# TensorE turns a tile only once the store of ten tiles back has landed

### What does this kernel compute?

```python
x = x + ga * attention(layernorm(x) * (1 + ca) + sa)
h = layernorm(x) * (1 + cb) + sb
assignments = argmax(h @ router_w)            # one expert of 14 for each of 8192 tokens
hid = gelu(h @ w1[e] + b1[e])                 # 128 -> 256
moe = (hid @ w2[e] + b2[e]) * weights         # 256 -> 128
x = x + gb * moe
```

### Which lines change?

Before the turn of tile j, from tile 10 on, TensorE also waits until the store of tile j-10 has landed. Nothing else is different: the slots, the loads, the stores and their own waits stay.

```diff
@@ -62,6 +62,7 @@
 AT_W1, AT_W2, AT_OUT = 2, 4, 5
 MAP_TURNED = 9
 BUFS = 4
+AHEAD = 10
 W1X = F + FH
 
 X_LATE = 12
@@ -1070,6 +1071,8 @@
                 if j == MAP_TURNED:
                     turn_map()
                 if in_range(j):
+                    if j >= AHEAD:
+                        pe.wait_ge(out_stored[(j - AHEAD) % SLOTS], 16 * ((j - AHEAD) // SLOTS) + 16)
                     turn_tile(j)
                 if PRIMED <= j - AT_W1 < NT:
                     expand(j - AT_W1)
```

### What does the profiler show before the change?

One profiled execution on the slowest core, in us unless ns is written; L12 is line 12 of the kernel. 1 busy time (PEld: TensorE's weight loads), 2 busy tenths in 40 slices (PEclk: granted clock), 3 DMA queues, 4 the chain that ended last, 5 costly groups with the idle time before them and its releaser, 6 DMA issues.

```text
span 625.7 us, 11858 instructions
## 1 busy us (share of the span) xinstructions
PE 478.5 (76%) x2531; PEld 266.8 (43%) x2531; DVE 558.6 (89%) x1430; ACT 542.7 (87%) x2310; POOL 497.6 (80%) x655
## 2 busy tenths in 40 slices
PE   5457877887787788887887887887776969988770
PEld 2123433333343343343333443333333649887760
DVE  6899999999999999999999999999999787887770
ACT  2599999999999999999999999999999646766650
POOL 4466777988899898999898989889977664777774
PEclk9555567556556755556556556556655588999995
DMA  6365454544554445454445555555552126666630
GB/s 192 107 188 140 135 136 135 153 144 153 153 156 145 149 144 152 142 145 136 144 136 143 155 155 173 186 167 157 151 158 102 52 88 194 193 191 196 189 123 0
DMA packets 75432, 91.66 MB, mean 146 GB/s; under 512 B 12925, under 2 KB 59043, under 8 KB 75359
## 3 DMA queue, kind: packets, MB, share of 16 engines
q1 hardware_dynamic: 66826, 72.93, 40.3%
q0 software_dynamic: 6560, 16.83, 7.2%
q10 hardware_dynamic: 1976, 1.15, 0.7%
HBM read 58.41 MB, written 33.29 MB: 147 GB/s over the span
## 4 chain that ended last, share of the span: by engine, by line
ACT 63%; DVE 14%; PE 7%; issue 6%; DMA 5%; POOL 2%; ACTq 1%; POOLq 0%; DVEq 0%; SPq 0%
ACT scores L785 61%; DVE neg_max L1218 5%; DMA out_dram<-out_room,ids_s 3%; PE scores L1052 2%; PE scores L1061 2%; POOL out_dram L761 2%; DMA x_s<-table 2%; DVE bn L1147 1%; PE scores L1044 1%; DVE w_e L1670 1%; DVE y_biased_s L1675 1%; DVE y_gated_s L1683 1%; DVE out_room L1689 1%; DVE h_t L1204 0%; ACTq L489 0%
## 5 line engine op out<-in xcount | busy, mean ns | idle before, releaser
L785 ACT ACTIVATE scores<-scores,neg_max 128x256 f32<-128x256 f32 x1024 | 467.0, 706 | 10.6 <-DVE neg_max L1218 10.4
L785 ACT ACTIVATION_READ_ACCUMULATOR scores<-scores,neg_max 128x1 f32 x1024 | 398.3, 467 | 0.0
L1218 DVE TENSOR_REDUCE neg_max<-scores 128x4 f32<-128x1024 f32 x256 | 308.6, 1208 | 4.8 <-PE scores L916 4.3
L916 PE MATMUL scores<-k_stack,q_stack 64*128 64x256 bf16 x1024 | 149.8, 392 | 68.6 <-ACT scores L785 59.5
L916 PEld LDWEIGHTS scores<-k_stack,q_stack 64*128 64x128 bf16 x1024 | 33.9, 106 | 153.1 <-ACT scores L785 113.6
L761 POOL DMA_INDIRECT out_dram<-out_room,ids_s x65 | 66.4, 1021 | 19.8 <-issue 15.8
L710 POOL DMA_INDIRECT table<-rows,place_i x64 | 66.0, 1032 | 19.9 <-issue 17.7
L817 ACT ACTIVATE hid<-scores,w_e 128x128 f32<-128x128 f32 x154 | 48.1, 364 | 19.5 <-PE scores L1052 19.3
L1052 PE MATMUL scores<-x_t,w_e 128*128 128x128 f32 x308 | 49.8, 286 | 1.4 <-ACT x_t L810 0.9
L944 PE MATMUL side_a<-w_gated,opt_t 128*128 128x128 f32 x128 | 49.8, 492 | 0.0
L651 POOL TENSOR_SCALAR xhat<-x_s,mv,rstd 128x128 f32<-128x128 f32 x62 | 49.0, 798 | 0.4 <-POOL rstd L642 0.4
(11 more groups left out here) (178 smaller groups left out, 854.6 us busy)
## 6 DMA issues: line engine op xcount, KB each, us to landing
x_s<-table SPq DMA_DIRECT2D x77, 192.5 KB, 2.7
q_stack<-parts_dram SPq DMA_DIRECT2D x192, 64.0 KB, 2.8
parts_dram<-parts SPq DMA_DIRECT2D x31, 384.0 KB
k_stack<-parts_dram SPq DMA_DIRECT2D x186, 64.0 KB, 2.2
mod_b<-mod_rows SPq DMA_DIRECT2D x32, 256.0 KB, 4.4
x_s<-in_x_dram SPq DMA_DIRECT2D x13, 256.0 KB, 5.1
w1x_s<-in_w1x_dram SPq DMA_DIRECT2D x7, 258.0 KB, 4.4
w_s<-in_w_dram SPq DMA_DIRECT2D x7, 256.0 KB, 4.4
```

The costliest lines, as they stand in the source:

```text
L785: last = act.activation(buf[:, k * L:k * L + L], buf[:, k * L:k * L + L], ACT.Exp, bias=neg_max[:, p, n:n + 1], accum_out=exp_sum[:, p, n: ...
L916: last = pe.matmul(scores[:, c, at:at + L], q_stack[p][r, g + j, t * P:t * P + P], k_stack[p][r, g + j, :], start=True, stop=True)
L1218: dve.tensor_reduce(to, scores[:, (PAIRS * b.n + i) % RING, :].rearrange("p (e j m) -> p e j m", e=2, j=2), AX_X, ALU.max, negate=True).th ...
```

### How long did it take before?

| | |
|---|---|
| median of 3 runs (range) | 626.09 us (625.81 to 628.41) |
| profiled execution, its span | 627.47 us, 625.7 us |
| PE busy | 478.5 us (76%) |
| DVE, ACT busy | 558.6 us (89%), 542.7 us (87%) |
| POOL busy | 497.6 us (80%) |
| 532 to 560 us: PE, DVE, ACT, POOL busy | 25.34, 23.33, 19.56, 21.60 us of 28 |
| 590 to 619 us: PE, DVE, ACT, POOL busy | 15.26, 15.25, 10.92, 21.86 us of 29 |
| granted TensorE clock, 532 to 590 us | 1.00 of full |

### What was expected?

GpSimd's stores were taken to set the pace, with the new wait only shrinking the queue of finished tiles. 626.09 us plus 0.6 us of stalls gave 626.7 us, 8 in 10 between 625.3 and 629.8.

### Did it help?

Run time went up by 1.0%.

| | before | changed |
|---|---|---|
| median of 10 runs each (range) | 628.42 us (625.81 to 629.33) | 634.21 us (631.97 to 637.47) |
| ratio, 95% interval | | 1.0105 (1.008 to 1.013) |
| span of the profiled execution | 625.7 us | 630.8 us |

The change costs 1.05%: the means differ by 6.6 us, the medians by 5.8 us. The ratios in this document come from the single runs and are not quotients of the medians beside them. The runs of before that were timed beside the changed kernel are included in the 628.42 us; the 626.09 us shown ahead of the prediction came from three runs alone.

The account below looks back on a forecast made before the run.

Parts of the forecast that it names:

- what bounds the stage: Last 90 us: GpSimd's stores set the pace, TensorE runs ahead; tile 57's queue shrinks from 6.8 to 1.7 us.
- only landings above about 4.1 us eat the slack: Loop of five stores: 5.1 us against GpSimd's 6.6 us; only longer landings stop GpSimd, each for up to 0.9 us.
- one or two such stalls, 0.6 us in sum: GpSimd's stops from long landings: one or two allowed, adding 0.6 us to 626.09 us.
- the start of the stage: After the gap before 522.50 the queue must grow again, so slack is thinnest there; no separate size given.
- The other side: Rival, slower: landings near 4 to 5 us common while loads share DMA engines, 0.4 us per round, 631 us; slower 0.22.

Follow-up runs that it names:

- the late wait alone: The change's wait ten stores back, but only from tile 26 on, tiles 10 to 25 turned without it; 632.17 us against 626.88 us before, ratio 1.0080.

### Why was the prediction wrong?

**The main cause of the 6.6 us** (the difference of the means; 5.8 us by the medians). TensorE's turn of tile j now waits for the landing of store j-10, and the output of tile j-5 can't be finished without that turn. Store n therefore starts no earlier than store n-5 plus its landing (2.8 us median, up to 4.9), plus 0.05 to the turn, 2.3 to 2.6 us from there to the finished output, and 0.8 to the start of the store: a closed loop. GpSimd, which sets the pace, takes 6.6 us for five stores. Once a landing takes more than about 3.5 us, GpSimd stands still (a stop, below, is such idle time ahead of a store beyond the 0.30 us that always pass), and in this stage nothing can make that up, since it is busy without a break otherwise. With the same wait on the issue of the store in place of its landing the kernel took 627.4 us (ratio 1.0013, interval 0.9998 to 1.0028); with the landing of twelve stores back 626.5 us (0.9999); with nine 649.9 us (1.0385). Before the change TensorE waited for landings only by way of the loads, each of which waits for the store 16 tiles back; some 6.8 us of finished tiles were queued for GpSimd, and none of its landings, up to 5.0 us, stopped GpSimd.

**Right: what bounds the stage.** The prediction said that GpSimd's stores set the pace, that TensorE is not the limit, and that the change can only shrink the queue of finished tiles. That held: tile 57 waited 1.6 us in the queue instead of 6.8, the forecast having been 1.7.

**Wrong: "only landings above about 4.1 us eat the slack".** This is the step that failed. The prediction took 2.6 us for the landing, 2.3 from the turn to the output and 0.2 for semaphores, 5.1 us for the loop, and so left a landing 1.5 us of slack above 2.6. The link from the finished output to the start of the store takes 0.8 us where GpSimd is waiting for it (583.26 to 584.05 in the changed kernel). While there was a queue, it ran hidden. It could be read in the kernel before: tile 5's output, where the queue was empty, was finished at 521.71 and its store started at 522.50.

```profile
521.42 0.29 DVE L1689 TENSOR_TENSOR out_room<-y_gated_s,x_s 128x128 f32<-128x128 f32 x1
```

With it the loop has 5.7 us at the median landing that I took, and 6.0 us at the 2.8 us of the changed kernel; the landing that starts to hurt is some 3.5 us and not 4.1. In the changed kernel's trace the turns that came 3.8, 3.8, 4.2, 4.3 and 4.0 us after the start of their store preceded the stops of tiles 23, 38, 39, 48 and 59, while those at 3.4 us and below preceded none, and the few above that without a stop came just behind another stop, which had given the loop time. Above a threshold of 4.1 us these five landings and store 5's of 4.9 us would have cost some 1.0 us together; above 3.45 us (6.6 - 2.3 - 0.05 - 0.8) they cost some 4 us. That is an estimate from this loop's sum. The rest of the 6.5 us of stops is mostly the fallen clock at the start (some 1.5 us) and one late store without a known cause (1.0 us), both below.

**Wrong in size: "one or two such stalls, 0.6 us in sum".** There were eight, with 6.5 us. A median and a maximum of landings say nothing of how many lie between. The trace of before records the landings of 44 of its 77 stores: three took over 4.1 us, but seven over 3.5, so the wrong threshold also made the stalls look rare. The Trainium skill, DMA: Bandwidth & Descriptors, section "Anatomy of one DMA — SWDGE (gpsimd) path", puts a fixed cost of about 2.0 us on such a DMA, most of it the receipt of the write in the target memory. By its fit a store of 64 KB would be some 2.15 us, an estimate from that page. The shortest landing here, 2.1 us, agrees; the landings of 3.7 to 4.9 us that made the loss lie far above it, and it is the measured ones that count here.

**Too small: the start of the stage.** The prediction saw that the slack is thinnest there. It did not see that store 5, started at 522.0 behind nine loads issued from 518.6 to 522.8 us, takes 4.9 us to land, and that TensorE, after 2.1 us without work, ran the next four microseconds at a granted clock of 0.60 and 0.55, that is mostly at the lower of its levels of 1.2 and 2.4 GHz. From the turn to the output it then took 2.9 and 3.2 us instead of 2.3. With the wait for tiles 10 to 25 alone the kernel lost 0.35%; with the wait from tile 26 on alone 0.80%. With eight matrix products put ahead of the wait of tile 15, which kept the clock at 1.00 there, the first two stops fell from 2.9 to 1.3 us in the trace, but the time did not come down (635.2 us, with a wide interval).

**Left out: the clock as a part of the loop.** In that last kernel the clock fell at two later places instead, after TensorE had idled 2.4 and 1.5 us, and the two longest stops, 2.3 and 2.1 us, stand there. With the wait from tile 26 on alone it also fell twice. Each time the way from the turn to the output grew to 2.9 to 3.3 us. With the wait on the issue it fell twice as well and cost nothing, as there was a queue. So in these traces the fall deepens stops of a loop that a long landing has made late, and by itself stops nothing. How much of the 6.6 us it is over all runs is open: the profiled execution of the changed kernel, at 632.6 us near the fast end of its runs (632.0 to 637.5), shows one fall in the stage where the loop is at work, the other runs have no trace.

**The other side was named, and came.** "Landings near 4 to 5 us are common, every round of five tiles loses 0.4 us, 12 rounds make it 631" was the rival that the prediction named; slower had 0.22 of the chances. It has the loop and nearly the size (6.5 us over some 14 rounds, 0.5 us each), but partly by luck. Landings of 4 to 5 us were not common, the median was 2.8; landings from 3.7 us on were enough because of the missing link. The losses are uneven, too: 1 us and more at some rounds, nothing at most.

### What carries over to other kernels?

A queue in front of the engine that sets the pace is what hides latency, so a wait that bounds how far the others run ahead is free only while its whole loop, at its long latencies and not at the median, fits into the pace times the distance. Count every link of that loop, also the one from the last producer to the bounding engine, which stays hidden as long as the queue is full; read it where the queue was once empty. Here one step of distance, from ten to nine, took the loss from 1.05% to 3.85%, and two in the other direction took it to zero.

### What did the runs show that I had not expected?

- From the finished output to the start of the store 0.79 to 0.80 us pass when GpSimd is waiting, in every kernel (521.71 to 522.50 before, 583.26 to 584.05 changed) and at every stop but those of tile 11 (1.09 us) and tile 49 (next point), against 0.30 us between two stores that are both ready.
- The store of tile 49 was late for no reason that the trace names: its output was finished at 584.14 and it started at 586.30, 2.16 us later, with GpSimd free from 585.03. It showed the same delay in the kernels with a distance of nine, with the late wait alone and with the added matrix products (2.17 us each); where this tile's output was finished 2.9 to 5.4 us ahead of its turn at GpSimd, as in the kernel before, it had no stop. It makes 1.0 of the 6.5 us. Its cause was not tried.
- An idle time of TensorE of the same length did not always bring its clock down: 2.06 us ahead of tile 15's turn was followed by a granted clock of 0.60 and 0.55, while in the kernel with the late wait alone 2.02 us ahead of tile 53's turn was followed by 1.00, and 1.57 us ahead of tile 61's by 0.61 and 0.54. What makes the difference was not tried.
- GpSimd can signal "issued" by a semaphore of its own after each indirect DMA without a cost that could be measured: 77 of them gave a ratio of 1.0013 (0.9998 to 1.0028).
